# The exponential of the causal attention takes its shift of -4 as a constant of the instruction

### Which function is being tuned?

```python
q, k = _rope(q, k)
att = jnp.einsum('bhtd,bhsd->bhts', q, k) / math.sqrt(DH)   # DH = 64, 16 heads
mask = jnp.triu(jnp.full((T, T), -jnp.inf, dtype=att.dtype), 1)
w = jax.nn.softmax(att + mask, axis=-1)
y = jnp.einsum('bhts,bhsd->bhtd', w, v)
...
x = x + _L0_ffn_ref(_layernorm(x, axis=-1), L0_ffn_kernel, L0_ffn_bias, L0_ffn_a, L0_ffn_b)
```

### Which lines change?

The activation computes exp(0.125 * in + bias). Before, bias was `shiftb`, a column of 128 float32 values in the tile `cst`, each set to -4.0 at the start. Now the Python number -4.0 is given in its place. Nothing else is changed; the column is still written at the start.

```diff
             if s >= EB_RING:
                 ac.wait_ge(b_y, s - EB_RING + 1)
             ac.activation(EB[s % EB_RING][:, :, q0:QT], pS[s % 2][:, :, q0:QT], AF.Exp, scale=0.125,
-                          bias=shiftb).then_inc(b_e, 1)
+                          bias=EXPB_SHIFT).then_inc(b_e, 1)
```

### What did one profiled run look like?

How to read it: one execution, slowest core, us unless ns; L and a number is a source line. 1 busy time by engine, 2 the same in 40 slices (tenths; PEclk the granted TensorE clock), 3 DMA queues, 4 the chain that set the end, 5 groups by cost and what they waited for, 6 DMA issues and landing times.

```text
span 1745.7 us, 43866 instructions; the slowest of 8 cores (1736.3 to 1745.7 us)
## 1 busy us (share of the span) xinstructions
PE 1537.2 (88%) x13344; PEld 786.5 (45%) x13344; DVE 1049.9 (60%) x1939; ACT 1268.8 (73%) x1904; POOL 515.1 (30%) x993
## 2 busy tenths in 40 slices
PE   2899978899999999999999996569997799989977
PEld 1344434455555555555555553224443344434443
DVE  3474469878788787878878785243625353424215
ACT  2766649899999999999989996013334678878990
POOL 3010015445444444444444445132624000000001
PEclk9899989999999999999999998789997699989999
DMA  9624131211111111110111111944004223221302
GB/s 181 114 54 110 33 74 54 80 32 36 50 19 43 38 31 49 32 55 19 44 36 31 50 19 52 136 73 97 1 1 93 39 69 82 65 71 32 103 11 76
DMA packets 130260, 99.78 MB, mean 57 GB/s; under 512 B 99683, under 2 KB 114147, under 8 KB 130038
## 3 DMA queue, kind: packets, MB, share of 16 engines
q1 hardware_dynamic: 113718, 82.10, 17.9%
q0 software_dynamic: 16320, 14.88, 6.0%
HBM read 67.79 MB, written 20.97 MB: 51 GB/s over the span
## 4 chain that ended last, share of the span: by engine, by line
PE 68%; ACT 11%; issue 7%; DVE 6%; DMA 4%; SPq 1%; POOL 1%; ACTq 0%; DVEq 0%; another core or an unknown queue 0%; POOLq 0%
PE pY L708 11%; PE pL L775 9%; PE pL L674 8%; PE pqk L586 7%; PE pD L695 6%; ACT EB L1258 5%; PE pL L683 4%; PE pS L804 4%; PE pYb L828 3%; PE pB L656 3%; PE pB L628 3%; PE pBb L628 3%; PE pBb L656 3%; ACT E L1229 2%; DMA V<-xn 2%
## 5 line engine op out<-in xcount | busy, mean ns | idle before, releaser
L1066 DVE TENSOR_TENSOR Sx<-pL,Gt 128x512 f32<-128x512 f32 x512 | 351.5, 687 | 145.6 <-PE pL L676 104.5
L1258 ACT ACTIVATE EB<-pS,cst 128x1024 bf16<-128x1024 f32 (+1 forms) x320 | 298.2, 990 | 73.1 <-PE pS L806 69.6
L1221 ACT ACTIVATE Gt<-pD 128x512 bf16<-128x512 f32 x512 | 307.2, 600 | 37.5 <-PE pD L695 29.4
L708 PE MATMUL pY<-V,E 128*128 128x129 bf16 x4096 | 307.9, 221 | 10.6 <-ACT E L1234 1.4
L708 PEld LDWEIGHTS pY<-V,E 128*128 128x128 bf16 x4096 | 258.6, 98 | 95.7 <-issue 47.3
L1234 ACT ACTIVATE E<-Sx 128x1024 bf16<-128x1024 f32 x256 | 272.4, 1064 | 14.2 <-DVE Sx L1068 13.7
L674 PE MATMUL pL<-Q,K 64*128 64x256 bf16 x1024 | 197.7, 273 | 21.0 <-ACT E L1229 10.4
L695 PE MATMUL pD<-Qn,K 128*128 128x256 bf16 x1024 | 195.9, 273 | 21.6 <-ACT Gt L1221 13.8
L676 PE MATMUL pL<-Q,K 64*128 64x256 bf16 x1024 | 200.0, 275 | 0.0
L1068 DVE TENSOR_TENSOR Sx<-pL,Gt 128x512 f32<-128x512 f32 x256 | 173.8, 679 | 0.0
L1231 ACT ACTIVATE E<-Sx 128x512 bf16<-128x512 f32 x256 | 162.9, 636 | 0.7 <-DVE Sx L1066 0.7
(11 more groups left out here) (184 smaller groups left out, 2448.8 us busy)
## 6 DMA issues: line engine op xcount, KB each, us to landing
x<-xN SPq DMA_DIRECT2D x32, 512.0 KB, 4.7
x<-x SPq DMA_DIRECT2D x32, 512.0 KB, 3.2
out<-x SPq DMA_DIRECT2D x16, 512.0 KB, 2.6
x<-fker SPq DMA_DIRECT2D x3, 2048.0 KB
x<-WoT SPq DMA_DIRECT2D x2, 2048.0 KB
xn<-xn SPq DMA_DIRECT2D x16, 256.0 KB, 2.1
w_q<-WqT POOLq DMA_DIRECT2D x2, 1024.0 KB, 24.9
w_k<-WkT POOLq DMA_DIRECT2D x2, 1024.0 KB, 41.4
```

The lines of the kernel that those rows point to most:

```text
L708: m = pe.matmul(pY[sg][:, VA * b:VA * (b + 1)], E[s % E_RING][:, sg, jj, 128 * b:128 * (b + 1)], V[:, 2 * k + jj, VA * h:VA * (h + 1)], st ...
L1066: m = ve.tensor_tensor(sx[:, 0, :], pL[2 * (s % 2)][:, :], gt[:, :], OP.add)
L1221: ac.activation(Gt[r % G_RING][:, :], pD[:, :], AF.Tanh).then_inc(s_g, 1)
L1258: ac.activation(EB[s % EB_RING][:, :, q0:QT], pS[s % 2][:, :, q0:QT], AF.Exp, scale=0.125, bias=shiftb).then_inc(b_e, 1)
```

### How long did it take before?

| | before |
|---|---|
| time, three runs (us) | 1749.04, 1751.42, 1828.97 |
| profiled execution: time, span of its slowest core (us) | 1747.49, 1745.7 |
| busy: TensorE, ScalarE, VectorE, GpSimd | 88%, 73%, 60%, 30% |
| attention B, first to last exponential (us from the start) | 1333.0 to 1699.4 |

### What was predicted before the run?

In attention B, TensorE paces turns with background matmuls, ScalarE's exponentials the others. From about 1750 us, 5.9 us for 65 blocks and perhaps a microsecond at unit starts were said to leave 1744.5 us, range 1738 to 1751.5.

### What happened to the run time?

New time over old: 0.993, so faster.

| | before | after |
|---|---|---|
| median time (us) | 1749.0 (1748.5 to 1751.4) | 1737.05 (1736.2 to 1739.2) |
| ratio, 95% interval | 1 | 0.993 (0.991 to 0.995) |
| profiled execution: span of the slowest core (us) | 1745.7 | 1737.3 |
| attention B, start of the first to end of the last exponential, median of the cores (us) | 368.3 | 357.6 |
| after the last exponential's end, median of the cores (us) | 45.2 | 44.1 |

The change took about 12 us away (by the interval 9 to 16), where 6 were forecast; the time lies 1 us under the stated range. Both rows of the table that speak of stretches are worked out from start times in the traces.

The account below looks back on a forecast made before the run.

Parts of the forecast that it names:

- the column's read costs about 91 ns: ScalarE's exponential in attention B: without the column operand, the full-size instruction goes from 1118 to about 1027 ns.
- the read is not hidden behind the exponential before it: Consecutive exponentials, late attention B: the whole 0.09 us comes off the interval; rival, read hidden, 1750 us, no separate chance.
- 65 blocks of 0.09 us give 5.9 us: Attention B: line 804 waited for the exponential 65 times in 320 blocks; each saves about 0.09 us on the path.
- blocks in which TensorE has background work give nothing: Attention B: while a turn carries background matmuls, TensorE sets the pace, so the shorter exponential saves nothing there.
- the most that TensorE would let through lies well under the 29 us of all 320 blocks: Attention B: 29 us at most from 320 blocks; TensorE, busy 107 of 120 us mid-stretch, stops that early.
- the microsecond for the starts of units: Starts of units in attention B: shorter exponentials that wait for logits may add a microsecond of saving.
- the strongest way to a slower end: Last stretch: denser TensorE work lowers its clock to 0.91 from 0.98, adding 9 us, about 1753 us; no separate chance.

Follow-up runs that it names:

- the base with plain DMAs: The kernel before with its 140 transposing DMAs as plain DMAs of the same bytes, column kept: 1726.8 us, ratio 0.988 to the kernel before.

### Why the time fell by twice what was forecast

The main cause of the 12 us: each exponential of attention B became 0.087 us shorter at full size (1118 to 1031 ns), because it no longer reads a column, and this shortened the distance to the next exponential in 144 of the 320 blocks, 13.6 us together; 28 blocks gave 3.2 us of it back. Attention B took 10.7 of its 368 us less. About 10 us of this is the shorter exponential's, and by the comparison at the end of this section the higher granted clock gave the other 2 us of the 12, about 1 in attention B and 1 at the end of the program.

A unit is, below, the run of 4 to 16 blocks of one pair of heads in one tile of 512 queries; there are 32.

- That the column's read costs about 91 ns, read from a pair of normalization exponentials with and without one (722 and 631 ns): right. It measured 87 ns at full size, and a second column added another 90 (1116 to 1206 ns). The Trainium skill, page "ScalarE: Activation LUTs", section "What ACT_TABLE_LOAD costs", gives about 93 ns for each pointer operand of 128x1; by that figure the trace agrees within 7 ns.
- That the read is not hidden behind the exponential before it, argued from an overlap of 0.12 us with and 0.11 us without a column: right. Exponentials in a row started 1.00 us apart with one column, 0.90 without, 1.09 with two. The same section of the Trainium skill has consecutive instructions overlap by about 93 ns; here it was 0.12 us with the column (1.114 - 0.997) and without (1.024 - 0.904), so the measurement decides for the size.
- That 65 blocks of 0.09 us give 5.9 us: this is the step that failed, the number of exponentials on the path. The 65 were the times that the trace put down TensorE's idle time before the logits matmul to the exponential. That row is no count of exponentials on the path. It fell short everywhere but in the first query tile: the four units that ScalarE paces throughout have 36 of these waits, worth 3.2 us, in 60 blocks, and gave 5.0 us; the 28 others have 29, worth 2.6 us, and gave 5.7 us (5.0 and 5.7 hold the clock's 1 us). The chain of waits of the kernel before would have come nearer: its piece for the exponential came 95 times in attention B, worth 8.6 us. Why the row is short was not settled.
- That blocks in which TensorE has background work give nothing: true of single blocks, whose exponentials stayed 1.32 us apart, but taken too far. A unit with background work also has turns without it. In the fourth unit of the last tile (16 blocks, medians of the cores) the intervals of blocks 2 and 3 went from 1.01 and 1.00 to 0.92 and 0.90 us, the next one from 1.13 to 1.32, and the unit from 17.55 to 17.37. Such remainders, mostly 0.1 to 0.4 us per unit, add up. With the constant put into those 28 units alone, in a kernel whose transposing DMAs were plain, they gave 5.1 us and the four gave 0.2.
- That the most that TensorE would let through lies well under the 29 us of all 320 blocks: right, it was 10.7. The sum itself has a slip: 1750 less 5.9 and less the microsecond for the starts of units is 1743.1, and not 1744.5. Even so it would be 6 us too high.
- That the strongest way to a slower end was a lower granted clock as TensorE works more densely: the sign was wrong. The time at the lower clock level in attention B fell from 64 to 55 us here, from 71 to 50 us where the transposing DMAs were plain, and rose to 83 us there with two columns. Where ScalarE let TensorE wait less, the clock stayed up longer.

What the clock gave was worked out from the traces and not isolated by a run. Taking for each unit but the first the shortest of the eight cores, where the clock differs little (outside the first tile these units have 20 us at the lower level before and 17 after), attention B gained 9.8 us, where the medians gained 10.8 by the same units. On the base with plain DMAs it was 10.1 and 10.6. So about 1 us of attention B is by this the clock's. Most of it lies in one unit, the first of the last tile, in which TensorE waits 5 us for a transposing DMA and comes back at the lower level: its fifth block took 1.5 to 2.0 us to the next on seven cores before, and 1.11 us on six cores after. The end of the program, in which no exponential runs, fell from 45.2 to 44.1 us; cores with only 3.4 us at the lower level in it took the same time from the last exponential's start in both kernels, 44.3 on one core before and 44.3 to 44.4 on three after, so this microsecond looks like the clock's too.

Of the 3.2 us given back, 2.7 lie in 27 later blocks of the same units, where TensorE's own work seems to set the pace once ScalarE is early, as in the step from 1.13 to 1.32 us above; this was read from the intervals. The other 0.4 us is the first unit's wait for the load of the triangle that VectorE multiplies by, 5.4 us before and 6.9 after on the slowest cores; whether that is chance was not looked into. That a narrower set of blocks in each unit carries the two savings of 0.09 us was read from the intervals and not tried alone.

### What carries over to other kernels?

A scalar operand that is the same for all partitions belongs in the instruction: as a column it cost ScalarE 0.09 us per instruction at each of the four sizes here, and a second column another 0.09, also in a row of instructions. To price a shorter instruction, do not count one waiter's row: follow the chain of waits, or compare the distance between starts with the instruction's length minus its overlap, block by block, because in a loop of two engines the slower one changes from turn to turn. And subtract what later turns give back: of 13.6 us gained here, 3.2 were. To tell such a gain from one of the clock, compare stretches that ran at the same granted clock in both kernels.

### What did the runs show of the hardware?

- The reads of two columns add up: 1031 ns with none, 1116 with one, 1206 with two, at 128x1024 from PSUM.
- TensorE's granted clock in the same 128 us late in attention B was 0.99, 0.96 and 0.92 of full speed with none, one and two columns in ScalarE's exponential, with the same matmuls in the program; the levels are 2.4 and 1.2 GHz. Longer waits of TensorE for ScalarE came with more time at the lower one (50, 71 and 83 us in attention B).
- The same saving reached the path at either level: seven units at 0.50 of full speed went from 29.5 to 28.2 us, fourteen at 1.00 from 163.1 to 160.8 us.
- Taking the transposing out of the 140 DMAs shortened the kernel by 20 us, nearly all ahead of attention B. In the kernel before, all but two of them took 2.3 to 3.2 us from issue to landing in the median of their groups. Which of them lay on the path was not looked into.
